# A routed expert stage's first products placed ahead of the preceding shared down products, its gathers and transposes moved earlier, and the evacuation's transfers moved later

**Trace summary.** One profiled execution on the slowest core, in us unless ns is written; L12 is line 12 of the kernel. 1 busy time (PEld: TensorE's weight loads), 2 busy tenths in 40 slices (PEclk: granted clock), 3 DMA queues, 4 the chain that ended last, 5 costly groups with the idle time before them and its releaser, 6 DMA issues.

```text
span 1484.9 us, 21867 instructions
## 1 busy us (share of the span) xinstructions
PE 1414.2 (95%) x7494; PEld 680.3 (46%) x7642; DVE 945.5 (64%) x1295; ACT 553.7 (37%) x1153; POOL 499.0 (34%) x424
## 2 busy tenths in 40 slices
PE   4999999999999999899999999999999999999998
PEld 1444444444444444445444444444444444444443
DVE  5687852333348889888889888979925732333343
ACT  4566322333233433345435454444233213333211
POOL 1221122221244575352625443543412122221353
PEclk9999999999999999999999999999999999999999
DMA  8899748888583467075426552455338158888595
GB/s 305 290 354 315 259 143 190 193 195 194 170 275 136 148 204 216 32 238 147 137 72 184 156 156 72 129 162 131 105 101 248 64 169 211 192 193 186 183 306 185
DMA packets 233724, 272.63 MB, mean 184 GB/s; under 512 B 132242, under 2 KB 156818, under 8 KB 230162
## 3 DMA queue, kind: packets, MB, share of 16 engines
q1 hardware_dynamic: 198594, 166.34, 39.3%
q10 hardware_dynamic: 23664, 67.66, 14.4%
q0 software_dynamic: 11360, 37.23, 9.2%
HBM read 168.39 MB, written 72.88 MB: 162 GB/s over the span
## 4 chain that ended last, share of the span: by engine, by line
PE 64%; DVE 12%; issue 7%; DMA 2%; ACT 2%; POOL 2%; SPq 0%; POOLq 0%; ACTq 0%; DVEq 0%
PE bank L1468 26%; PE bank L1587 13%; PE bank L1482 13%; PE bank L1612 7%; DVE region L1145 3%; DMA rows<-sorted_y,slots 1%; PE side L1118 1%; DVE region L1151 1%; PE side L1600 1%; DVE sgh L1836 1%; POOL rows L665 1%; DVE rows L578 1%; PE side L1251 1%; POOL hs L1795 1%; DVE rows L689 1%
## 5 line engine op out<-in xcount | busy, mean ns | idle before, releaser
L1468 PE MATMUL bank<-xT,wb 128*128 128x512 bf16 x2609 | 604.9, 380 | 27.5 <-DMA xT<-region 17.9
L1468 PEld LDWEIGHTS bank<-xT,wb 128*128 128x128 bf16 x2688 | 256.8, 98 | 322.8 <-issue 30.1
L1795 POOL TENSOR_TENSOR hs<-sgh,hs 128x512 bf16<-128x512 f32 x126 | 158.4, 1257 | 639.6 <-ACT hs L1687 639.3
L1482 PE MATMUL bank<-wb,hs 128*128 128x512 bf16 x1509 | 357.4, 382 | 2.2 <-POOL hs L1795 0.5
L1482 PEld LDWEIGHTS bank<-wb,hs 128*128 128x128 bf16 x1536 | 149.1, 98 | 176.4 <-issue 3.8
L1587 PE MATMUL bank<-wr,region 128*128 x913 | 224.1, 381 | 5.9 <-issue 4.7
L1687 ACT ACTIVATE hs<-sgh 128x512 bf16<-128x512 f32 x128 | 80.9, 632 | 361.2 <-DVE sgh L1836 356.5
L1836 DVE TENSOR_TENSOR sgh<-bank,sgh 128x512 f32<-128x512 f32 x128 | 88.0, 688 | 158.4 <-PE bank L1468 157.5
L1145 DVE TENSOR_TENSOR region<-region 128x1024 f32<-128x1024 f32 x128 | 182.7, 1451 | 0.9
L1784 POOL DMA_INDIRECT region<-xnd,idxs x78 | 74.2, 951 | 225.8 <-DMA region<-region 221.1
L1151 DVE TENSOR_REDUCE region<-region 128x256 f32<-128x2048 f32 x64 | 146.3, 2286 | 2.2
(11 more groups left out here) (178 smaller groups left out, 1344.4 us busy)
## 6 DMA issues: line engine op xcount, KB each, us to landing
wb<-wsplit ACTq DMA_DIRECT2D x42, 1024.0 KB
wb<-wsplit ACTq DMA_DIRECT2D x42, 512.0 KB
sorted_y<-region SPq DMA_DIRECT2D x78, 256.0 KB
wsplit<-wb SPq DMA_DIRECT2D x8, 1536.0 KB, 7.5
wr<-wall SPq DMA_DIRECT2D x6, 1536.0 KB, 9.1
rows<-x SPq DMA_DIRECT2D x32, 256.0 KB, 5.3
region<-xln SPq DMA_DIRECT2D x128, 64.0 KB, 3.3
xnd<-rows SPq DMA_DIRECT2D x30, 256.0 KB, 4.4
```

The costliest lines, as they stand in the source:

```text
L1468: m = e.matmul(ps[:], wb[:, w % 2, wp, at:at + P], xt[:, xp, c, :], start=(i == 0), stop=(i == 3 * NDC - 1))
L1482: m = e.matmul(psD[tt][:], hs[:, s % 2, hp, tt * P:(tt + 1) * P], wb[:, w % 2, wp, at:at + D], start=(first and i == 0), stop=(last and i ...
L1795: e.tensor_tensor(hs[:, s % 2, 1, :], sgh[:, s % 2, :], hs[:, s % 2, 0, :], ALU.subtract).then_inc(S("h_lo").sem, 1)
```

**Old kernel.**

- median of 3 executions: 1490.2 us (1486.56 to 1494.47)
- the profiled execution: 1486.62 us, its span 1484.9 us
- PE busy: 1414.2 us, 95% of the span
- DVE, ACT, POOL busy: 945.5, 553.7, 499.0 us
- L1468, gate and up products of the slots: 604.9 us (one group of it)
- L1587, up products of the routed blocks: 224.1 us
- L1612, down products of the routed blocks: 111.5 us

**Task.**

```python
def ffn(x):                                   # 2048 rows of 512
    shared = silu(x @ sw1.T) * (x @ sw2.T) @ sw3.T        # 2048 hidden
    scores = sigmoid(x @ router_w.T)                      # 8 experts
    top2   = top_k(scores + expert_bias, 2)
    # each row goes through its two experts (256 hidden), weighted by its normed scores
    routed = sum(weight[e] * ((silu(x @ w1[e].T) * (x @ w2[e].T)) @ w3[e].T) for e in top2)
    return shared + routed
x = x + 0.5 * ffn(layernorm(x))
x = x + attention(layernorm(x))
x = x + 0.5 * ffn(layernorm(x))
```

**Patch.** PE enters a routed stage with the up products of block 0 first, into `psS[0]` instead of a bank (`psH_of`), then the down products of the slot before (`flush`), then block 1. The wait for the evacuation (`ev`) stands behind the up products of block 1. DVE makes the hidden values of block 0 ahead of the evacuation's sums. `vec_idx` stands one slot earlier (slots 20 and 112); the first three gathers and the first three transposes stand in slots 21 and 113 (`GATHER_SLOT`; the gathers were in 22 and 115, the transposes at the head of the routed stage), and the gathers wait for the split of weights that their buffers depend on instead of for all splits. SP stores the evacuated rows behind the result of block 0, and loads those of the second stage's evacuation in slot 115 instead of 113. At the end of a stage `hidden_T(38)` stands behind the gate products as before, and `down_of(38)` in the middle of the up products of that slot.

```diff
-            UNIT - 2, EV_AT[1] - 4, EV_AT[2] - 2, EV_AT[3] - 3, EV_AT[5] - 3, EV_AT[6] - 2, EV_AT[8] - 3)
+            UNIT - 2, EV_AT[1] - 4, EV_AT[2] - 2, EV_AT[3] - 3, EV_AT[5] - 3, EV_AT[6] - 2, EV_AT[8] - 1)
...
+        GATHER_SLOT = [s + 3 for s in LIST_SLOT]
...
+        def psH_of(k):
+            return psH[k % 2] if k else psS[0]
...
 # SP
+                    for f in range(2):
+                        if s == GATHER_SLOT[f]:
+                            for k in range(RX):
+                                rows_T(f, k)
...
-                    for k in range(RX):
-                        rows_T(k)
-                    Evac(8 if f else 1).sp_store(e)
                     for k in range(NB):
                         if k + RX < NB:
-                            rows_T(k + RX)
+                            rows_T(f, k + RX)
                         if k:
                             store(k - 1)
+                        if k == 1:
+                            Evac(8 if f else 1).sp_store(e)
...
 # PE, products() and slot()
                         if c == NDC // 2:
                             sides(s, between)
+                            if gu and s in ROUTED_AT:
+                                block[ROUTED_AT.index(s)][1](NB - 1)
...
                     if s in ROUTED_AT:
-                        last_block(ROUTED_AT.index(s))
+                        block[ROUTED_AT.index(s)][0](NB - 1)
...
 # PE, routed()
                     e.wait_ge(S("p_slot").sem, f + 1)
+                    expert_of(0)
                     e.wait_ge(S("w_low").sem, len(SPLITS))
                     e.wait_ge(S("side_read").sem, pieces_before(ROUTED_AT[f]))
+                    up(0, lambda: None)
+                    flush(ROUTED_AT[f] - 1)
                     e.wait_ge(S("h_mul").sem, ROUTED_AT[f])
-                    e.wait_ge(S("ev").sem, 4 * (8 if f else 1) + 4)
-                    for k in range(NB):
-                        up(k, lambda: hidden_T(k - 1) if k else None)
-                        if k:
-                            down_of(k - 1)
+                    for k in range(1, NB):
+                        up(k, lambda: hidden_T(k - 1))
+                        if k == 1:
+                            e.wait_ge(S("ev").sem, 4 * (8 if f else 1) + 4)
+                        down_of(k - 1)
...
                 for s in range(START, SLOTS_ALL):
                     if s in ROUTED_AT:
-                        flush(s - 1)
                         routed(ROUTED_AT.index(s))
...
 # POOL
-                        e.wait_ge(S("w_low").sem, len(SPLITS))
+                        e.wait_ge(S("w_low").sem, split_done("down", NU + E - 2))
...
-                        if s == ROUTED_AT[f] - 1:
+                        if s == GATHER_SLOT[f]:
                             for k in range(RX):
                                 gather_rows(f, k)
...
 # DVE
-                        if s == LIST_SLOT[f] + 3:
+                        if s == LIST_SLOT[f] + 2:
                             vec_idx(e, o, f)
...
-                    Evac(8 if f else 1).vec_sum(e, o)
...
-                    for k in range(NB):
-                        if k:
-                            hidden_T(k - 1)
+                    hidden(0)
+                    Evac(8 if f else 1).vec_sum(e, o)
+                    for k in range(1, NB):
+                        hidden_T(k - 1)
                         hidden(k)
                     hidden_T(NB - 1)
```

More of the change, by code:

```diff
@@ L974, in macaron @@
         LIST_SLOT = [s + 4 for s in ROUTE_SLOT]
-        assert all(LIST_SLOT[f] + 3 < ROUTED_AT[f] for f in range(2))
+        GATHER_SLOT = [s + 3 for s in LIST_SLOT]
+        assert all(GATHER_SLOT[f] < ROUTED_AT[f] for f in range(2))
         PIECES = [t[TURNED] + ("third", n, 0) for n, t in enumerate(TILE)]
@@ L1934, in hidden @@
                             e.wait_ge(S("r_hbl").sem, NB * f + k - 1)
-                        e.tensor_tensor(hf[k % 2], psH[k % 2][:, HC:2 * HC], sg[k % 2], ALU.mult).then_inc(
+                        e.tensor_tensor(hf[k % 2], psH_of(k)[:, HC:2 * HC], sg[k % 2], ALU.mult).then_inc(
                             S("r_mul").sem, 1)
```

25 lines of the change are left out of this document (12 added, 13 removed).

**Estimate beforehand.** PE bounds the kernel, with 64% of the chain. Entries -8.2 us and ends +1.1 us sum to -7.1, taking the 1490.2 us median to 1483 us, range 1476.5 to 1489, just inside the 0.5% (7.45 us) bound.

**After the run.** The kernel now needs 0.56% less time.

The median of the changed kernel is **1479.5 us** (six executions, 1478.0 to 1481.8) against 1489.0 us for the kernel before in the same rounds; the ratio is 0.9944, its 95% interval 0.9925 to 0.9963. So the change is faster by 0.4 to 0.6%: one measurement stands just beyond the bound that the prediction named, one just inside it. The profiled execution took 1479.0 us, its span 1477.3 us.

A forecast was written before the change was run, and what follows sets the result against it.

The forecast's parts named there:

- The entries: Entries of both routed stages: PE's lost 4.9 and 3.6 us vanish, less 0.3 us for number loads, giving -8.2 us.
- the number's load: PE's load of the expert's number, now behind slot 21's down products: 0.15 us booked per entry, bounds nothing to 1.32 us.
- The wait for POOL's low part: Stage entries: PE's 0.17 us wait for POOL's low part of slot 22 goes, covered by block 0's 12 products.
- the wait for the evacuation: Stage entries: PE's wait for DVE's evacuation sums goes, as only block 0's down products now need them.
- The 1.7 us of clock in it: Entry of stage one: PE ran at 1.2 GHz after a 2.13 us wait, costing 1.7 us, counted as gain.
- DVE half a microsecond ahead of PE: Entries: DVE's hidden values, sums and copy take 4.9 us against PE's 5.4 us; covered thinly, by 0.5 us.
- The rows: Block 0's transposed rows, gathered from 206.6, land at 214.6 to 216.2 against a need at 218.4; hidden in both stages.
- A wait for transposed rows ahead of block 0: At the stage entries: PE waiting there for these rows was named as a sign that the forecast is wrong.
- rows late: Rival, first entry: transposes beside the weight reload take 4 us more, PE waits 2 us, clock may fall; 1487 us, 10%.
- The ends: Ends of both stages: block 38's result comes 0.5 to 0.7 us later and leads; +0.55 us each, +1.1 together.
- The wait right ahead of the attention's transposes: End of stage one: PE's wait was to grow from 3.23 to near 4.4 us; no growth would mean wrong.
- The clock at the end of stage one: Rival: PE's longer wait there makes a fall to 1.2 GHz likelier, costing 1.7 us; 1485 us, chance 24%.

The follow-up runs named there:

- e3: Changed kernel with PE's and DVE's old order at the entries, gathers and transposes still early; entries took 13.9 and 13.6 us.
- e4: As e3, but the load of the expert's number stands ahead of the down products of slot 22 (115) and the evacuation wait; entries 13.0 and 12.9 us.
- e7: Changed kernel with DVE's evacuation sums ahead of the hidden values of block 0 again, as before; entry two took 11.55 us.
- e8: The changed kernel itself, unedited, measured again on another occasion; 1482.0 us against 1487.1 us for the kernel before, ratio 0.9959.
- e6: Changed kernel with block 38's turn in the middle of the gate products and its down products directly behind them; 1477.5 us, ratio 0.9924 to the kernel before.
- e1: Changed kernel with block 38's down products directly behind its turn, as before the change; ends took 35.1 and 19.0 us.
- e2: Changed kernel with the list, first gathers and first transposes in their old slots, PE's new order kept; 1488.2 us against 1487.4 us for the kernel before.
- e9: e6 with the 1 MB weight reload for slot 24 moved from slot 21 into the routed stage at block 12; 1478.1 us, ratio 0.9921 to the kernel before.

**Why the prediction was right, step by step.**

Forecast 1483.0 us, range 1476.5 to 1489.0; measured 1479.5 and 1482.0.

- **The entries, forecast -8.2 us.** Right in mechanism and nearly in size. In the pair of profiles they gave -5.05 and -3.76, -8.8 together. Without the clock, -3.4 (14.02 to 10.59) and -3.7 (14.3, the mean of three profiles, to 10.58): -7.1, where the forecast without its 1.7 us of clock has -6.5. The rest is the 0.15 us per entry booked for the number's load, which costs nothing where it now stands, and what PE's other small waits were worth. The wait for POOL's low part, the wait for the evacuation, the number's load and the wait for the hidden values went as listed. e3 brought them back together, e4 shows the number's load by itself and e7 the order of DVE; POOL's low part and the evacuation were not taken apart.
- **The 1.7 us of clock in it.** Mis-sized: two of three profiles of the kernel before have that fall, so it is worth some 1.1 us on average. In the mean granted clock of all executions, 0.9945 before and 0.9944 after, it can't be seen; whether it is given back elsewhere or lost in the scatter (0.001 is 1.5 us) stays open.
- **DVE half a microsecond ahead of PE.** Right: the sums end at 222.29 and the copy at 222.67, PE needs it at 223.35, so 0.7 us were left. e7 spends more than that, and PE waits.
- **The rows.** The first gather came where it was forecast (206.6 less the 2.9 us of lead-in; 203.29). The landing was the weakest step: from the first gather to the issue of its transpose forecast 3.5 us, measured 4.4 to 4.9; from there to the landing forecast 4.5 to 6.1 us with 2 us and more to spare, measured 5.5 to 8.2 us. In four of six profiles (e8, e6, e1, e7) PE lost 0.2 to 0.85 us by it. A wait for transposed rows ahead of block 0 is one of the signs of being wrong that the prediction named; the profile of the result is one of the two without it, which is luck. The rival "rows late" had the cause, the reload beside them, and put its price at 2 us and a fall of the clock; it came often, but at less than half of that, and the clock stayed up. The Trainium skill (DMA: Bandwidth & Descriptors, Queues, rings and completion order) has the DMA engines take their queues in turn; the prediction's estimate by that rule was 9 us and 0.7 us of lateness. The trace agrees that a reload beside them slows the transposes, but none of the six took 9 us: 7.8 to 8.2 us in e1, e6 and e7, 5.5 to 7.1 us in the other three, and 4.1 us once the reload is gone.
- **The ends, forecast +0.55 us each.** Right in mechanism: the result leads, PE's 0.6 us only lengthen the waits. In the pair of profiles the two waits grew as forecast, to 0.99 + 3.35 = 4.3 us at the end of stage one (forecast 4.4, in one place instead of two: DVE's late sums now hold slot 25 as well) and to 2.31 us at the end of stage two (forecast 1.9; the transfer of the gathers took 5.73 us in that execution). Over all profiles the order of after has 4.1 and 1.8 us there, the order of before 3.5 and 0.9. The wait right ahead of the attention's transposes, which the prediction named as the sign, did not grow by itself (3.1 us on average against 3.4); what grew is the wait ten microseconds ahead of it (0.99 us in five of six profiles, 0.56 us in one of the kernel before). The size of the ends over all profiles is smaller than booked, +0.1 and +0.2 us, with the scatter said above.
- **The clock at the end of stage one, a rival at 24%.** It was there in the profile, at the 1.7 us forecast for it, and yet it was no rival: the kernel before pays it too, and one profile without it made it look like something new. The Trainium skill (TensorE: Matmul & The Clock Gate, HAM oscillation) expects a lower clock behind a wait for a transfer. At this wait (2.7 to 4.5 us) the trace agrees in 10 of 13 profiles; at the two waits for rows ahead of block 0 in e2 (2.04 and 2.17 us) in one. The six waits ahead of block 0 in the kernel before (1.7 to 2.5 us, two of them with a fall), one of which the prediction counted for that rule, are for the evacuation and the number's load and not for a transfer of rows.
- **The sum.** -7.1 at the entries and +0.3 at the ends make -6.8 us; the clock-free count gives -6.6 with a standard error of 0.6. The forecast of -7.1 came to the same by luck in its parts, two errors that offset each other: a gain of the clock that the mean clock doesn't show, and ends priced too high. And that the first median lies 3.5 us under the forecast can be put down to the clock of those six executions and to the start from 1490.2 us: the later medians of the kernel before are 1487.1 to 1489.2 us.

**What to carry to other kernels.**

When a wait on the bottleneck engine is filled with work from behind it, look at what that work needs and at what runs beside its transfers: here the order alone won 2.6 us at the two entries and the earlier rows alone 0.8; the two together gave 7.1. At the end of a stage, move the producer of the last result forward, not the bottleneck's idle time: the cheaper step was the one that brought the result 1.3 us sooner than the change did. And to tell half a percent from chance, compare span times granted clock and local stretches, and profile the kernel before more than once.

**What the runs showed of the hardware.**

- At the entry of stage one a transpose of 128 rows took 4.1 us from issue to landing with no reload beside it (e9) and 5.5 to 8.8 us with a 1 MB reload issued 1.6 to 2.1 us earlier (eight profiles, e3 and e4 among them); it landed 0.7 to 1.0 us behind that reload each time, whether the reload took 6.8 or 9.6 us.
- The same wait was followed by 1.2 GHz in one execution and by 2.4 GHz in another (2.16 and 2.21 us in the kernel before; 0.81 and 1.00 granted in stages one and two of one profile), so a single profile can't say whether a wait costs 1.7 us more.
- PE's load of a number from memory cost nothing that shows where no wait of PE stood ahead of it (the kernel after, no idle time ahead of block 0), and 0.7 to 0.9 us behind the wait for the evacuation (e3 against e4).
